# Norm scales between two expert layers: from POOL's power to a DVE bit guess with Newton rounds

## The chip, the core and the metric

One core of one Trainium2 chip runs the program. The metric is the device time of one execution in microseconds, taken over a few runs. Engines are named as in the profile: PE (TensorE matmul), PEld (its weight loads), DVE (VectorE), ACT (ScalarE), POOL (GpSimd), SP (SyncE, which issues DMAs).

## The reference

A residual chain of four blocks over 2048 tokens of width 128. Each block sees a layer-normed copy of `x` and adds to `x`:

```
x = x + attention(layernorm(x))          # 8 heads, all-to-all over 2048 tokens
x = x + experts_64_top6(layernorm(x))    # plus a shared expert
x = x + lookup(layernorm(x))             # gather from row 0 by computed index, weighted, times W_out
x = x + experts_8_top2(layernorm(x))
layernorm(x) = (x - mean) / sqrt(var + 1e-5)
```

The change concerns the last two layer norms: those of the lookup block and of the second expert block.

## The kernel before

Tokens lie on the 128 partitions in 16 tiles of 128; four tiles are a chunk (`NC` = 4 chunks of 512 tokens). Attention runs first (until about 412 us), then the 64 experts of the first layer over pairs of slot tiles (until about 597 us), whose rows land in DRAM (`y_scratch`). What follows, up to about 810 us, is the stretch between the two expert layers, and the 39 tiles of the second expert layer close the program.

In the stretch between, POOL gathers the expert rows: 16 tiles x 6 choices = 96 indirect DMAs into `GB` (`gathers`, L1378), in order, at most two in flight (`IN_FLIGHT`); each place of `GB` is used once, so gathers never wait for DVE. DVE combines the six rows of a tile with their weights (`combined`, L1779 to L1782: product, sum, add to `X`, norm statistics). When a chunk's four tiles are combined, `moments_of` (L1787) makes mean and variance; POOL's `chunk_scale` (L1386, L1388) makes 1 / sqrt(var + eps) for the four tiles as an addition and a power; DVE's `scaled` (L1794) writes the normed rows `XN`; PE transposes them (`chunk_turned`, L832), ACT copies them out (L1172), and PE computes the lookup's offsets (L842) and later the router of the second layer (L851).

Each chunk is scaled twice: once for the lookup ("moments2", "xn2_ready"), and once, after the lookup has been added to `X` (`looked_up`), for the router ("moments3", "xn3_ready"). The order on DVE is written out by hand: chunk q's lookup is scaled together with chunk q-1's router, and combining of chunk q+1 is put between the steps of the lookup (`lookup_index`, `filled`, `looked_up`). So there is one lookup scale alone (chunk 0), then three pairs of a router and a lookup scale, and one router scale alone (chunk 3). In the last pair the lookup of chunk 3 goes ahead of the router of chunk 2.

POOL has an order of its own: all 24 gathers of chunk 0, then for each further chunk six gathers, the scales, and 18 gathers. After the gathers come the scatters of normed rows to the second layer's slots (`chunk_dispatch`, L1396, eight a chunk) with the last scales between them. POOL works this list in order, so a scale waits for the gathers or scatters ahead of it, and a scale whose moments are not there holds those behind it. `scaled` waits for the semaphore `rstd_chunk`, counted over all scales of the program.

On DVE `step(...)` issues an instruction and makes the engine wait until it has finished, where the next one reads what it wrote.

Of the kernel before, what the change touches and what calls it, by code (L numbers as in the profile page):

```python
# [17 lines left out]
NC = T // CH  # L18
# [6 lines left out]
EPS = 1e-5  # L25
# [8 lines left out]
NYP = 4  # L34
I1 = 512
ROUND = 1.5 * 2.0 ** 23
XW = P + 1 + E1
TILES1 = (T * TOP1 + E1 * (P - 1)) // P
BLOCKS1 = E1 * T // P
# [87 lines left out]
def build(nc, a, out):  # L127

    f32, bf16, f32r, i32 = mybir.dt.float32, mybir.dt.bfloat16, mybir.dt.float32r, mybir.dt.int32
    ALU, ACT, AX = mybir.AluOpType, mybir.ActivationFunctionType, mybir.AxisListType  # L130
# [4 lines left out]
    y0_dram = nc.dram_tensor("y0_scratch", (2 * PAIRS0, P, P), f32, kind="Internal").ap()  # L135
    slots_dram = nc.dram_tensor("slots_scratch", (BLOCKS1 + 1, P, XW), f32, kind="Internal").ap()
    sums_dram = [nc.dram_tensor(f"sums_scratch{i}", (T + P, P), f32, kind="Internal").ap() for i in range(2)]

    ctx = ExitStack()
    with ctx:  # L140
        def sb(name, shape, dt=f32, stack=ctx):
            return stack.enter_context(nc.sbuf_tensor(name, shape, dt))
# [3 lines left out]
        def sem(name):  # L146
            if name not in sems:
                sems[name] = ctx.enter_context(nc.semaphore(name))
            return sems[name]
# [4 lines left out]
        X = sb("X", [P, NT, P])  # L154
        XN = sb("XN", [P, NT, XW])
        XT = sb("XT", [P, T])
        TQ = sb("TQ", [P, CH])
        stats = sb("stats", [P, NT, 6])
        moments = sb("moments", [P, NT, 2])
        rstd = sb("rstd", [P, NT])  # L160
        half = sb("half", [P, NT])
# [9 lines left out]
        gw1 = sb("gw1", [P, E1])  # L171
        padrow = sb("padrow", [P, XW])
        sc = sb("sc", [P, NT, E0])
# [100 lines left out]
        lmax = sb("lmax", [P, 4, 8], f32, lk)  # L274
# [29 lines left out]
        sparse = ExitStack()  # L304
        XG = [sb(f"XG{i}", [P, XW], f32, sparse) for i in range(NXG)]
        XTT = [sb(f"XTT{i}", [P, P], f32, sparse) for i in range(2)]
# [18 lines left out]
        TURN_OF_LOOKUP = (0, 2, 4, 5)  # L325
        TURN_OF_ROUTER = (1, 3, 6, 7)
# [7 lines left out]
        NS = len(SUBS)  # L334
# [900 lines left out]
        def _(pool):  # L1235
            gp = nc.gpsimd
# [142 lines left out]
                                          bass.IndirectOffsetOnAxis(ap=slotc[:, t, k:k + 1], axis=0)).then_inc(  # L1379
                                              sem(f"gathered{g % IN_FLIGHT}"), 16)  # L1380

            def chunk_scale(n, name, q):

                t = slice(4 * q, 4 * q + 4)
                pool.wait_ge(sem(name), q + 1)
                gp.tensor_scalar(rstd[:, t], moments[:, t, 1], EPS, None, ALU.add).then_inc(sem("var_chunk"), 1)  # L1386
                pool.wait_ge(sem("var_chunk"), NS + n + 1)
                gp.tensor_tensor(rstd[:, t], rstd[:, t], half[:, t], ALU.pow).then_inc(sem("rstd_chunk"), 1)  # L1388

            def chunk_dispatch(q, first=0, last=4):  # L1390

                pool.wait_ge(sem("rows_ready"), q + 2)
# [7 lines left out]
            gathers(0, 0, 4 * TOP0)  # L1400
            for q in range(1, NC):
                gathers(q, 0, TOP0)
                if q >= 2:
                    chunk_scale(TURN_OF_ROUTER[q - 2], "moments3", q - 2)
                chunk_scale(TURN_OF_LOOKUP[q - 1], "moments2", q - 1)
                gathers(q, TOP0, 4 * TOP0)
            pool.wait_ge(sem("padded"), 48)
            chunk_dispatch(0, 0, 2)
            chunk_scale(TURN_OF_LOOKUP[NC - 1], "moments2", NC - 1)
            chunk_scale(TURN_OF_ROUTER[NC - 2], "moments3", NC - 2)  # L1410
            chunk_dispatch(0, 2, 4)
            chunk_dispatch(1)
            chunk_dispatch(2)
            chunk_scale(TURN_OF_ROUTER[NC - 1], "moments3", NC - 1)
            chunk_dispatch(3)
            pool.wait_ge(sem("x_kept"), 16 * NC)

# [10 lines left out]
        def _(dve):  # L1428
            v = nc.vector
            TS_, TT, STT = v.tensor_scalar, v.tensor_tensor, v.scalar_tensor_tensor  # L1430
# [10 lines left out]
            def step(ins):  # L1441

                dve.wait_ge(sem("dve_step"), marked(ins))
# [171 lines left out]
            for u in range(N_PAIRS):  # L1615
# [3 lines left out]
                rnd, c, g, half, n, hp = pair_of(u)  # L1619
# [161 lines left out]
                step(TT(X[:, t, :], X[:, t, :], routed[:, :], ALU.add))  # L1781
                step(v.bn_stats(stats[:, t, :], X[:, t, :]))  # L1782

            def moments_of(q, name):

                for t in range(4 * q, 4 * q + 4):
                    last = v.bn_aggr(moments[:, t, :], stats[:, t, :])  # L1787
                last.then_inc(sem(name), 1)

            def scaled(n, q, name):  # L1790

                dve.wait_ge(sem("rstd_chunk"), NC + NS + n + 1)
                for t in range(4 * q, 4 * q + 4):
                    last = TS_(XN[:, t, 0:P], X[:, t, :], moments[:, t, 0:1], rstd[:, t:t + 1], ALU.subtract, ALU.mult)  # L1794
                last.then_inc(sem(name), 1)

            def lookup_index(q):
# [16 lines left out]
                TS_(ng, off, -1.0, None, ALU.is_le)  # L1814
                step(TS_(idx, mag, 300.0, ROUND, ALU.min, ALU.add))
                step(STT(adj, idx, ROUND, mag, ALU.subtract, ALU.is_gt))
                step(STT(mag, idx, ROUND, adj, ALU.subtract, ALU.subtract))
                step(TS_(adj, mag, -2.0, float(P), ALU.mult, ALU.add))
# [6 lines left out]
                v.reciprocal(lmax[:, :, :], lmax[:, :, :])  # L1825
                step(TS_(mag, mag, ROUND, None, ALU.add))
                TT(wt, wt, lmax[:, :, :].unsqueeze(3).to_broadcast([P, 4, 8, PT]), ALU.mult)
                step(TS_(TS[:, t, 32:64], mag, ROUND, None, ALU.subtract))
                STT(TS[:, t, 0:32], TS[:, t, 32:64], -16.0, idx, ALU.mult, ALU.add).then_inc(sem("ts_ready"), 1)
# [80 lines left out]

            for i in range(4):
                combined(0, i)
            moments_of(0, "moments2")
            step(v.memset(over[:, :, 0:1], 1.0))
            for q in range(NC - 1):
                if q >= 1:
                    scaled(TURN_OF_ROUTER[q - 1], q - 1, "xn3_ready")
                scaled(TURN_OF_LOOKUP[q], q, "xn2_ready")
                if q >= 1:
                    router1_logits(q - 1)  # L1920
                combined(q + 1, 0)
                if q >= 1:
                    router1_chosen(q - 1)
                lookup_index(q)
                if q >= 1:
                    router1_slots(q - 1)
                combined(q + 1, 1)
                if q == 0:
                    lookup_tables()
                if q < NC - 2:  # L1930
                    filled(q)
                    combined(q + 1, 2)
                    looked_up(q)
                    moments_of(q, "moments3")
                    combined(q + 1, 3)
                    moments_of(q + 1, "moments2")
                else:
                    filled(q, lambda: combined(NC - 1, 2))
                    combined(q + 1, 3)
                    moments_of(q + 1, "moments2")  # L1940
                    looked_up(q)
                    moments_of(q, "moments3")
            scaled(TURN_OF_LOOKUP[NC - 1], NC - 1, "xn2_ready")
            scaled(TURN_OF_ROUTER[NC - 2], NC - 2, "xn3_ready")
            lookup_index(NC - 1)
# [1 line left out]
            router1_chosen(NC - 2)  # L1947
            filled(NC - 1, lambda: router1_slots(NC - 2))
            looked_up(NC - 1)
            moments_of(NC - 1, "moments3")  # L1950
            scaled(TURN_OF_ROUTER[NC - 1], NC - 1, "xn3_ready")
            router1_logits(NC - 1)
            router1_chosen(NC - 1)
# [106 lines left out]
```

## Time and profile before

| | us |
|---|---|
| median of 3 runs | 944.89 (939.5 to 947.52) |
| the profiled execution, its own time | 947.36 |
| its span, first to last instruction | 945.6 |
| busy PE / DVE / ACT / POOL in the span | 695.9 / 641.1 / 451.1 / 441.5 |

The profile is one execution. Busy time is the time in which an engine worked on instructions; register, semaphore and DMA-issuing instructions are not counted. A row of a timeline gives start, length, engine, line and operation, and in brackets how long the engine stood idle before it and what ended that. The page's 40 slices, of 23.6 us each, give busy tenths:

```profile
PE   4799999889988987864898999103353462599992
...
DVE  5899998889888987773566664127678974144442
...
POOL 4230002542153224463666677467766654255552
```

### The profile page before, as it was taken

How to read it: one execution, taken by the hardware profiler on the slowest of the kernel's cores; microseconds unless marked ns; L12 is line 12 of the kernel's file. 1: busy time of each engine (PE TensorE's matmuls, PEld its weight loads, DVE VectorE, ACT ScalarE, POOL GpSimd, SP SyncE). 2: the span in 40 equal slices, each digit the busy share in tenths (PEclk: the TensorE clock that was granted, in tenths of full speed). 3: DMA queues.
4: the chain of work that ended last, by engine and by line, in shares of the span. 5: the costliest groups of instructions: out<-in, count | busy, mean ns of one | idle time of the engine just before them, and what ended most of it. 6: DMA issues, size and time to landing. Idle time of an engine off the chain costs nothing.

```text
span 945.6 us, 17392 instructions
## 1 busy us (share of the span) xinstructions
PE 695.9 (74%) x5944; PEld 411.6 (44%) x5945; DVE 641.1 (68%) x1333; ACT 451.1 (48%) x620; POOL 441.5 (47%) x674
## 2 busy tenths in 40 slices
PE   4799999889988987864898999103353462599992
PEld 3322232222222222342788999102123131599991
DVE  5899998889888987773566664127678974144442
ACT  4788888778877875610333444101010110355650
POOL 4230002542153224463666677467766654255552
PEclk9999999999999999977999999655555555699997
DMA  7999999999997001070677566211112111133336
GB/s 231 309 270 312 312 270 310 311 285 297 302 311 312 1 12 38 21 172 28 188 233 227 153 171 165 56 42 42 50 45 53 50 43 39 39 50 49 50 48 148
DMA packets 83479, 142.91 MB, mean 151 GB/s; under 512 B 10736, under 2 KB 75728, under 8 KB 81888
## 3 DMA queue, kind: packets, MB, share of 16 engines
q1 hardware_dynamic: 57744, 118.07, 42.4%
q0 software_dynamic: 12784, 17.40, 8.1%
q10 hardware_dynamic: 12864, 6.33, 2.4%
q8 instruction: 49, 0.80, 0.4%
q14 instruction: 38, 0.31, 0.1%
HBM read 116.57 MB, written 101.34 MB: 230 GB/s over the span
## 4 chain that ended last, share of the span: by engine, by line
PE 54%; DMA 12%; DVE 11%; ACT 7%; issue 7%; POOL 4%; another core or an unknown queue 3%; SPq 2%; POOLq 0%; DVEq 0%; ACTq 0%
PE PS L640 12%; PE PS L625 8%; PE PS L972 7%; DMA GB<-y_scratch,slotc 7%; PE PS L614 7%; ACT PB L1106 4%; PE PS L982 3%; DMA XP<-slots_scratch 3%; PE PS L808 3%; PE PS L795 3%; PE PS L797 3%; POOL slots_scratch L1396 2%; PE PS L783 2%; DVE routed L1780 1%
## 5 line engine op out<-in xcount | busy, mean ns | idle before, releaser
L1618 DVE TENSOR_SCALAR PS<-PS 128x1024 f32<-128x1024 f32 x244 | 291.7, 1229 | 36.7 <-PE PS L614 23.1
L1106 ACT ACTIVATE PB<-PS 128x1024 f32<-128x1024 f32 x224 | 226.5, 1026 | 59.7 <-PE PS L625 54.4
L640 PE MATMUL PS<-PB,VS 128*32 128x256 f32 x2048 | 165.1, 395 | 0.0
L1320 POOL DMA_INDIRECT slots_scratch<-XN,slot x96 | 93.0, 969 | 69.5 <-ACT PB L1106 39.0
L614 PE MATMUL PS<-QS,KP 64*128 64x512 bf16 (+1 forms) x576 | 99.5, 361 | 29.8 <-ACT PB L1106 18.4
L1378 POOL DMA_INDIRECT GB<-y_scratch,slotc x96 | 97.1, 1011 | 51.6 <-DMA GB<-y_scratch,slotc 34.2
L625 PE MATMUL PS<-QM,KP 64*128 64x512 bf16 (+1 forms) x576 | 100.7, 365 | 3.6 <-DVE PS L1618 3.4
L1422 POOL DMA_INDIRECT sums_scratch<-YO,XG x39 | 60.7, 1557 | 59.9 <-DVE YO L1987 58.7
L972 PE MATMUL PS<-XTT,WB 128*128 128x128 f32 x624 | 78.0, 280 | 0.1
L972 PEld LDWEIGHTS PS<-XTT,WB 128*128 128x128 f32 x624 | 74.6, 196 | 0.4 <-issue 0.4
L832 PE MATMUL PS<-CF,XN 128*128 128x128 f32 x32 | 8.9, 434 | 89.3 <-DVE XN L1794 89.3
L625 PEld LDWEIGHTS PS<-QM,KP 64*128 64x128 bf16 x576 | 25.1, 93 | 105.9 <-issue 54.0
L640 PEld LDWEIGHTS PS<-PB,VS 128*32 128x32 f32 x2048 | 40.8, 108 | 67.3 <-issue 67.0
L1361 POOL COPY WQ<-W0GU 128x192 f32 x160 | 55.8, 349 | 27.5 <-issue 22.9
L1172 ACT COPY XT<-PS 128x512 f32<-128x512 f32 x8 | 4.7, 586 | 125.5 <-PE PS L832 125.5
L1328 POOL TENSOR_TENSOR X<-X,TQ 128x256 f32<-128x256 f32 x7 | 5.1, 726 | 120.3 <-DVE TQ L1548 120.3
L614 PEld LDWEIGHTS PS<-QS,KP 64*128 64x128 bf16 x576 | 26.0, 94 | 77.4 <-ACT PB L1106 54.9
L1980 DVE COPY XTT<-PS 128x128 f32<-128x128 f32 x39 | 11.4, 292 | 68.2 <-PE PS L960 68.2
L1161 ACT ACTIVATE SP<-PS 96x256 f32<-96x256 f32 x80 | 30.4, 380 | 45.0 <-PE PS L797 45.0
L1219 ACT COPY WB<-W1GU 128x1024 f32 x39 | 40.7, 1046 | 22.7 <-PE PS L972 14.9
L1138 ACT COPY YP<-PS 128x256 f32<-128x256 f32 x80 | 29.8, 373 | 40.9 <-PE PS L808 40.8
L1724 DVE COPY XQ<-PS 128x256 f32<-128x256 f32 x54 | 22.8, 425 | 35.6 <-PE PS L783 35.6
(289 smaller groups left out, 1332.5 us busy)
## 6 DMA issues: line engine op xcount, KB each, us to landing
y_scratch<-YP SPq DMA_DIRECT2D x80, 128.0 KB, 2.1
slots_scratch<-slots_scratch SPq DMA_DIRECT2D x1, 8768.0 KB, 33.2
W0GU<-in_w0gu SPq DMA_DIRECT2D x1, 6144.0 KB
XP<-slots_scratch SPq DMA_DIRECT2D x80, 64.0 KB, 2.6
XP<-slots_scratch ACTq DMA_DIRECT2D x80, 64.0 KB, 2.7
W1GU<-in_w1gu SPq DMA_DIRECT2D x8, 512.0 KB, 4.0
W0D<-in_w0d SPq DMA_DIRECT2D x1, 3072.0 KB
XG<-slots_scratch SPq DMA_DIRECT2D x39, 68.5 KB
```

The lines of the kernel that those rows point to most:

```text
L614: last = mm(o, keys, QS[g][r, x], start=first, stop=True, skip_group_check=not first)
L625: last = mm(o, keys, QM[g][r, x], start=False, stop=True, skip_group_check=True)
L640: last = mm(PS[32 * j:32 * j + 32, at:at + HALF], VS[:, n, g * HG + j, :], PB[u // 2 % 3][:, 2 * (j % 2) + j // 2, q], start=(n == 0 and h ...
L972: last = mm(PS[:, at + k * P:at + (k + 1) * P], WB[j % 2][:, w], XTT[j % 2][:, :], start=True, stop=True)
L1106: A(PB[u // 2 % 3][:, 2 * hp:2 * hp + 2, :], pair_banks(u).rearrange("p (j q) -> p j q", j=2), ACT.Exp).then_inc(sem("exp_done"), 1)
L1161: A(SP2[i % 2][:, 0:2 * P], PS[0:H0, (2 + i % 2) * BANK:(2 + i % 2) * BANK + 2 * P], ACT.Silu).then_inc(sem("pair_silu"), 1)
L1219: nc.scalar.copy(WB[j % 2][:, :], W1GU[:, ds(expert, 1), :].squeeze(1)).then_inc(sem("w_placed"), 1)
L1320: gp.indirect_dma_start(slots0_dram.rearrange("b p d -> (b p) d"), bass.IndirectOffsetOnAxis(ap=slot0[:, t, k:k + 1], axis=0), XN[:, t, 0: ...
L1361: gp.tensor_copy(WQ[j % 6][:, :], W0GU[:, ds(expert, 1), :].squeeze(1)).then_inc(sem("wq_ready"), 1)
L1378: gp.indirect_dma_start(GB[:, t, k, :], None, y0_dram.rearrange("b p d -> (b p) d"), bass.IndirectOffsetOnAxis(ap=slotc[:, t, k:k + 1], ax ...
L1422: gp.indirect_dma_start(sums_dram[j % 2][:, :], bass.IndirectOffsetOnAxis(ap=XG[j % NXG][:, P:P + 1].bitcast(i32), axis=0), YO[j % 4][:, : ...
L1618: TS_(pair_banks(u), pair_banks(u), 4.0, 0.0, ALU.mult, ALU.max).then_inc(sem("relu_done"), 1)
```

## The change

On POOL `chunk_scale` and its eight calls go; POOL only gathers and scatters in this stretch. On DVE `moments_of` waits for its own last instruction instead of signalling POOL, and `scaled` computes the reciprocal root itself: variance plus eps, a first guess from the float's bits read as an integer (times -0.5 plus a constant, written back as an integer), and three Newton rounds of three instructions, on 4 numbers in each of 128 partitions. The scratch is `lmax`, which DVE alone writes and reads. The earlier norms of the program keep their power on POOL.

```diff
--- before.py
+++ after.py
@@ -34,6 +34,7 @@
 NYP = 4
 I1 = 512
 ROUND = 1.5 * 2.0 ** 23
+ROOT_GUESS = float(0x5F3759DF)
 XW = P + 1 + E1
 TILES1 = (T * TOP1 + E1 * (P - 1)) // P
 BLOCKS1 = E1 * T // P
@@ -1379,14 +1380,6 @@
                                           bass.IndirectOffsetOnAxis(ap=slotc[:, t, k:k + 1], axis=0)).then_inc(
                                               sem(f"gathered{g % IN_FLIGHT}"), 16)
 
-            def chunk_scale(n, name, q):
-
-                t = slice(4 * q, 4 * q + 4)
-                pool.wait_ge(sem(name), q + 1)
-                gp.tensor_scalar(rstd[:, t], moments[:, t, 1], EPS, None, ALU.add).then_inc(sem("var_chunk"), 1)
-                pool.wait_ge(sem("var_chunk"), NS + n + 1)
-                gp.tensor_tensor(rstd[:, t], rstd[:, t], half[:, t], ALU.pow).then_inc(sem("rstd_chunk"), 1)
-
             def chunk_dispatch(q, first=0, last=4):
 
                 pool.wait_ge(sem("rows_ready"), q + 2)
@@ -1400,18 +1393,12 @@
             gathers(0, 0, 4 * TOP0)
             for q in range(1, NC):
                 gathers(q, 0, TOP0)
-                if q >= 2:
-                    chunk_scale(TURN_OF_ROUTER[q - 2], "moments3", q - 2)
-                chunk_scale(TURN_OF_LOOKUP[q - 1], "moments2", q - 1)
                 gathers(q, TOP0, 4 * TOP0)
             pool.wait_ge(sem("padded"), 48)
             chunk_dispatch(0, 0, 2)
-            chunk_scale(TURN_OF_LOOKUP[NC - 1], "moments2", NC - 1)
-            chunk_scale(TURN_OF_ROUTER[NC - 2], "moments3", NC - 2)
             chunk_dispatch(0, 2, 4)
             chunk_dispatch(1)
             chunk_dispatch(2)
-            chunk_scale(TURN_OF_ROUTER[NC - 1], "moments3", NC - 1)
             chunk_dispatch(3)
             pool.wait_ge(sem("x_kept"), 16 * NC)
 
@@ -1781,15 +1768,22 @@
                 step(TT(X[:, t, :], X[:, t, :], routed[:, :], ALU.add))
                 step(v.bn_stats(stats[:, t, :], X[:, t, :]))
 
-            def moments_of(q, name):
+            def moments_of(q):
 
                 for t in range(4 * q, 4 * q + 4):
                     last = v.bn_aggr(moments[:, t, :], stats[:, t, :])
-                last.then_inc(sem(name), 1)
+                step(last)
 
             def scaled(n, q, name):
 
-                dve.wait_ge(sem("rstd_chunk"), NC + NS + n + 1)
+                t = slice(4 * q, 4 * q + 4)
+                var, root, left_over = (lmax[:, i, 0:4] for i in range(3))
+                step(TS_(var, moments[:, t, 1], EPS, None, ALU.add))
+                step(TS_(root.bitcast(i32), var.bitcast(i32), -0.5, ROOT_GUESS, ALU.mult, ALU.add))
+                for i in range(3):
+                    step(STT(left_over, root, -0.5, root, ALU.mult, ALU.mult))
+                    step(TT(left_over, left_over, var, ALU.mult))
+                    step(STT(rstd[:, t] if i == 2 else root, left_over, 1.5, root, ALU.add, ALU.mult))
                 for t in range(4 * q, 4 * q + 4):
                     last = TS_(XN[:, t, 0:P], X[:, t, :], moments[:, t, 0:1], rstd[:, t:t + 1], ALU.subtract, ALU.mult)
                 last.then_inc(sem(name), 1)
@@ -1910,7 +1904,7 @@
 
             for i in range(4):
                 combined(0, i)
-            moments_of(0, "moments2")
+            moments_of(0)
             step(v.memset(over[:, :, 0:1], 1.0))
             for q in range(NC - 1):
                 if q >= 1:
@@ -1931,15 +1925,15 @@
                     filled(q)
                     combined(q + 1, 2)
                     looked_up(q)
-                    moments_of(q, "moments3")
+                    moments_of(q)
                     combined(q + 1, 3)
-                    moments_of(q + 1, "moments2")
+                    moments_of(q + 1)
                 else:
                     filled(q, lambda: combined(NC - 1, 2))
                     combined(q + 1, 3)
-                    moments_of(q + 1, "moments2")
+                    moments_of(q + 1)
                     looked_up(q)
-                    moments_of(q, "moments3")
+                    moments_of(q)
             scaled(TURN_OF_LOOKUP[NC - 1], NC - 1, "xn2_ready")
             scaled(TURN_OF_ROUTER[NC - 2], NC - 2, "xn3_ready")
             lookup_index(NC - 1)
@@ -1947,7 +1941,7 @@
             router1_chosen(NC - 2)
             filled(NC - 1, lambda: router1_slots(NC - 2))
             looked_up(NC - 1)
-            moments_of(NC - 1, "moments3")
+            moments_of(NC - 1)
             scaled(TURN_OF_ROUTER[NC - 1], NC - 1, "xn3_ready")
             router1_logits(NC - 1)
             router1_chosen(NC - 1)
```

## Rows read from the trace of the kernel before

**Rows 1.** Windows: stretch, length, busy PE, PEld, DVE, ACT, POOL; clock, DMA, GB/s.

```profile
599.10:683.70 84.60, 15.78 (x47) 8.02 (x48) 41.06 (x94) 4.51 (x7) 59.10 (x60) 0.50 0.17 45
683.70:809.90 126.20, 56.39 (x230) 31.52 (x229) 89.17 (x308) 16.20 (x29) 80.08 (x84) 0.53 0.16 46
```

**Rows 2.** The chain of waits, 595 to 815 us: its summary by line.

```profile
by line: DMA GB<-y_scratch,slotc 29.5%; issue 14.5%; POOL slots_scratch L1396 6.8%; DVE routed L1780 5.3%; DVE GB L1779 3.4%; POOL rstd L1388 2.9%; POOL GB L1378 2.7%; PE PS L851 2.2%; DVE XN L1794 2.2%; PE PS L902 1.9%; PE PS L832 1.5%; DV
```

**Rows 3.** The waits of DVE, 640 to 815 us (total, times, longest).

```profile
DVE XN L1794 <- POOL rstd L1388: 17.8, 6, 6.2
```

**Rows 4.** Timeline of DVE, chunks 0 and 1: start, length, instruction, idle before.

```profile
640.29 0.38 DVE L1787 BATCH_NORM_AGGREGATE moments<-stats 128x2 f32<-128x6 f32 x4
...
646.09 1.19 DVE L1794 TENSOR_SCALAR XN<-X,moments,rstd 128x128 f32<-128x128 f32 x4 [5.34 <-POOL rstd L1388]
...
656.14 0.96 DVE L1779 TENSOR_TENSOR GB<-GB,wtok 128x768 f32<-128x768 f32 x1
...
676.83 0.38 DVE L1787 BATCH_NORM_AGGREGATE moments<-stats 128x2 f32<-128x6 f32 x4
...
682.34 1.11 DVE L1794 TENSOR_SCALAR XN<-X,moments,rstd 128x128 f32<-128x128 f32 x4 [5.14 <-POOL rstd L1388]
...
683.68 1.25 DVE L1794 TENSOR_SCALAR XN<-X,moments,rstd 128x128 f32<-128x128 f32 x4 [0.23 <-POOL rstd L1388]
```

**Rows 5.** Timeline of POOL around its first scales.

```profile
643.62 0.95 POOL L1378 DMA_INDIRECT GB<-y_scratch,slotc  x1 [0.57 <-DMA GB<-y_scratch,slotc]
...
646.18 1.08 POOL L1378 DMA_INDIRECT GB<-y_scratch,slotc  x1 [0.20 <-issue]
...
653.50 0.95 POOL L1378 DMA_INDIRECT GB<-y_scratch,slotc  x1 [0.56 <-DMA GB<-y_scratch,slotc]
...
679.95 0.95 POOL L1378 DMA_INDIRECT GB<-y_scratch,slotc  x1 [0.40 <-DMA GB<-y_scratch,slotc]
...
683.83 1.09 POOL L1378 DMA_INDIRECT GB<-y_scratch,slotc  x1 [0.18 <-issue]
```

**Rows 6.** Timeline of DVE where chunks 2 and 3 are scaled.

```profile
719.79 0.38 DVE L1787 BATCH_NORM_AGGREGATE moments<-stats 128x2 f32<-128x6 f32 x4
...
721.68 1.24 DVE L1794 TENSOR_SCALAR XN<-X,moments,rstd 128x128 f32<-128x128 f32 x4 [0.48 <-POOL rstd L1388]
...
755.93 0.38 DVE L1787 BATCH_NORM_AGGREGATE moments<-stats 128x2 f32<-128x6 f32 x4
...
757.78 1.25 DVE L1794 TENSOR_SCALAR XN<-X,moments,rstd 128x128 f32<-128x128 f32 x4 [0.47 <-POOL rstd L1388]
...
761.85 0.42 DVE L1804 TENSOR_TENSOR OL<-PS,bol 128x256 f32<-128x256 f32 x1 [2.81 <-issue]
...
783.32 0.38 DVE L1787 BATCH_NORM_AGGREGATE moments<-stats 128x2 f32<-128x6 f32 x4
...
789.87 1.11 DVE L1794 TENSOR_SCALAR XN<-X,moments,rstd 128x128 f32<-128x128 f32 x4 [6.17 <-POOL rstd L1388]
```

**Rows 7.** Timeline of DVE: its smallest instructions, each waiting for the one before.

```profile
423.81 0.15 DVE L1691 TENSOR_TENSOR tcol<-CF,tcol 128x2 f32<-128x2 f32 x1
424.00 0.16 DVE L1692 SCALAR_TENSOR_TENSOR tcol<-tcol 128x2 f32<-128x2 f32 x1
424.20 0.38 DVE L1693 TENSOR_SCALAR tcol<-tcol 128x2 f32<-128x2 f32 x1
...
693.00 0.18 DVE L1894 RECIPROCAL rmax<-rmax 128x4 f32<-128x4 f32 x1
693.22 0.19 DVE L1895 TENSOR_TENSOR XN<-pm,rmax 128x32 f32<-128x32 f32 x1
```

**Rows 8.** Timeline of DVE (L1828, twice) and of POOL: where both engines meet.

```profile
655.67 0.22 DVE L1828 TENSOR_SCALAR TS<-ix 128x128 f32<-128x128 f32 x1
...
697.89 0.36 DVE L1828 TENSOR_SCALAR TS<-ix 128x128 f32<-128x128 f32 x1
...
656.30 1.61 POOL L1378 DMA_INDIRECT GB<-y_scratch,slotc  x1 [0.53 <-DMA GB<-y_scratch,slotc]
```

## The prediction

> **What bounds the kernel now.** I read the page first: its 40 slices show TensorE and DVE nearly full up to 600 us and TensorE full again after 820, with no engine full between. The change touches only that middle stretch, so I went on to the windows of it, the chain of waits through it, the waits of DVE, and the timelines of DVE and POOL where a chunk is scaled. The windows [rows 1] split it at 684 us. Before, POOL is busy 59.1 of 84.6 us and DVE only 41.1; after, DVE is busy 89.2 of 126.2 us. So the gathers set the pace first, and DVE with its round trips to TensorE afterwards. The chain [rows 2] says the same: its largest item is the landing of gathers (29.5%), then come DVE's own lines, POOL's scatters, and 2.9% of POOL's power instruction, the thing that is removed. DVE stood still before its norm for 17.8 us in 6 waits on that power [rows 3]. This sum is the tempting gain, and it has to be split by place, because most of each wait is the gathers or scatters that are queued ahead of the scale on POOL: the scale itself opens a pause of only 1.6 us between two gathers [rows 5].
>
> **The price of one scale on DVE.** The new code has eleven instructions of 128x4 in a row: two one-tensor ones, three multiplications of two tensors, six fused ones, each waiting for the one before. The trace of before has no such chain of eleven, but it has its like in 128x2: 0.15 and 0.16 us long, and 0.19 and 0.20 us from one start to the next (at 424 us [rows 7]). At 128x4 and 128x32 a reciprocal takes 0.18 and the next starts 0.22 later (at 693 us [rows 7]). So 2 x 0.20 + 3 x 0.19 + 6 x 0.20 = 2.17, and 0.03 for the first hand-over: S = 2.2 us from the end of the moments to the start of the norm. The lower bound is 2.0 (0.18 a step: the shortest row and its hand-over). The upper one is 2.7: eleven times 0.22 is 2.42, and both one-tensor instructions may be stretched as L1828 was, from 0.22 to 0.36 us while POOL built descriptors [rows 8], which is 0.3 more. I take 2.2, from the nearest shape.
>
> **Place by place.** There are eight scales: one alone (chunk 0's lookup), three pairs of a router and a lookup scale, one alone at the end. The four norm instructions behind a scale keep their 1.1 to 1.25 us.
>
> *Chunk 0's lookup* (moments end 640.67, norm 646.09 [rows 4]). DVE will norm at about 643, 3 us sooner, but that is not what counts: the next combine waits for gathers. Combine 1 of chunk 1 starts at 656.14 [rows 4], 2.6 us after its last gather was issued at 653.50 [rows 5], with DVE busy up to it. Both arms arrive together, so the gain is the smaller one, that of the gathers. POOL's gap around this scale is 644.57 to 646.18 = 1.6 us, where the idle before a gather is otherwise 0.4 to 0.6 [rows 5]: 1.1 us earlier (bounds 1.0 and 1.2). DVE's 3 us hide behind the landing of the gathers.
>
> *First pair* (router 0, lookup 1). Moments end 677.21, the second norm ends 684.93: 7.72 us, of which DVE waits 5.1 and 0.2 for POOL [rows 4], since gathers up to 679.95 stand ahead of the scales [rows 5]. Afterwards this takes 2 S + 1.11 + 1.25 = 6.76. The moments now end with a wait of their own, 0.1 us by estimate (at most the group's 0.38 [rows 4]). With the 1.1 from above: -1.1 + 0.1 + 6.76 - 7.72 = -1.96 us so far. POOL's gathers go on without their pause of 2.93 us [rows 5], so from here on they are further ahead of DVE than before, and nobody waits for them. That is why the saved POOL time earns nothing more.
>
> *Second pair* (router 1, lookup 2). Here POOL had answered almost at once: moments end 720.17, the second norm ends 722.92 [rows 6], 2.75 us. Now 6.76 + 0.1 = 6.86: +4.11 us. *Third pair* (lookup 3, router 2): 756.31 to 759.03, 2.72 us [rows 6]; now 6.86: +4.14 us. In both, TensorE transposes both normed chunks, in order, before the products that DVE waits for: the index step at 761.85 stands 2.8 us behind the second norm [rows 6]. So the time of both scales is on the path.
>
> *Last scale* (router 3). Moments end 783.70, norm at 789.87: 6.17 us of waiting [rows 6], as POOL issues eight scatters before it. Now S = 2.2: -3.97 us. The last eight scatters follow the slots as before, and POOL is free by then.
>
> Sum: -1.96 + 4.11 + 4.14 - 3.97 = +2.3 us, in general 7 S - 13.1. It is nothing at S = 1.87. All behind it (scatters, expert tiles, stores) shifts whole. The scales issue no DMA, and the queue of SP is not touched. The profiled execution took 947.36 us, so it would take 949.7; it lies 2.5 above the median of the runs, 944.89, and the forecast for the median is 944.89 + 2.3 = 947.2 us.
>
> **A rule weighed.** A gather issued beside the 0.96 us product of two tensors took 1.61 us instead of 0.95 [rows 4, 5, 8], so such an instruction can hold POOL. The Trainium skill says this in GPSIMD Engine Reference, "Key points": POOL shares its SBUF interfaces with VectorE and contends with instructions that read two SBUF inputs or run in a two-port mode. Nine of the eleven new ones read two tensors. By the rule POOL could be held for all of them, 9 x 0.16 = 1.4 us at the first scale, the only one where gathers still matter, and the sum would be +3.7 instead of +2.3; by the row a gather waits for one instruction to end, and these last 0.16, which is nothing. I stay with +2.3.
>
> **Rivals.**
> *Faster: eleven short steps cost DVE less than one power cost POOL.* POOL's scale holds it 1.6 us with its gap. If DVE took half, S = 0.8, the sum is 7 x 0.8 - 13.1 = -7.5: 937.4 us. It gains from S below 1.87 on, that is below 0.17 us a step (11 x 0.167 + 0.03). Against it: no dependent step in the trace goes below 0.19 from start to start [rows 7], however small. GPSIMD Engine Reference in the Trainium skill says under "Key points" that DVE is structurally about twice as fast at elementwise work; by that rule the scale would cost DVE 0.8 us. Chance 0.05.
>
> *Faster by cover: half of each pair hides.* TensorE could take the first normed chunk while DVE scales the second, and the 2.8 us that DVE waits behind each pair would shrink. One S in each of the last two pairs would then cost nothing: 2.3 - 4.4 = -2.1, 942.8 us. For it: the transpose of the first does start earlier. Against it: the product and index step wait for the second norm, and TensorE's queue is in order. Chance 0.08.
>
> *Slower by over 1%: each step collides with POOL.* If all eleven are stretched to about 0.32 us from start to start, as L1828 was [rows 8] and the 128x2 one at 424.20 (0.38 [rows 7]), S = 3.5 and the sum is +11.4: 956.3 us. It passes 1% (9.4 us) from S = 3.2 on, 0.29 a step, in the pairs at 720 and 756 us, where POOL still issues gathers and scatters. Against it: both stretched rows are one-tensor instructions, two in eleven. Chance 0.07.
>
> **How the numbers follow.** Forecast 0.80, rivals 0.05, 0.08, 0.07. The forecast's own bounds are 7 x 2.0 - 13.1 = +0.9 and 7 x 2.7 - 13.1 = +5.8: 945.8 to 950.7 us. Medians of few runs scatter too (939.5 to 947.52 here), and the cover rival ends at 942.8, so the range goes from 942.5 to 952.0. About 1% is what a measurement of this kernel tells from no change. The forecast (+0.2%) and the cover rival lie within it, the first rival (-0.8%) mostly: faster 0.03, same 0.89, slower 0.08.
>
> **What would show it.** In the changed profile POOL has no power there, and gathers run without the 1.6 and 2.9 us pauses, ending some 6 us sooner. DVE shows eleven instructions before each norm: 2.2 us from moments to norm. The second norm of the first pair ends about 2 us sooner than before, those of the second and third pair about 2 and 6 us later, and the last norm starts some 2 later. The first expert tile's products move by the same. The sum is wrong if a step is not 0.2 us, if DVE still waits for gathers after 684 us, or if the 2.8 us behind the pairs shrink.

## The result, and the profile after

| | before | after |
|---|---|---|
| median of the runs, us | 941.77 (11 runs, 937.69 to 947.52) | 950.99 (11 runs, 945.76 to 968.22) |
| ratio after / before | | 1.0095, 95% interval 1.0066 to 1.0125 |
| profiled execution, its time and span, us | 947.36, 945.6 | 950.04, 948.0 |

The changed kernel is slower by some 9 us (6.2 to 11.8 by the interval). The forecast was +2.3 us. The run of 968.22 us was in a slower state (granted clock 0.846, the others 0.849 or more), and the ratio leaves it out. That the time itself, 950.99, lies inside the range of 942.5 to 952.0 owes something to luck: the three runs shown ahead of the prediction had a higher median than the eleven above. The direction was right, and a term of several microseconds was missing.

The two spans differ by only 2.4 us, because what lies ahead of the first gather, which the change doesn't touch, took 599.13 us before and 596.11 after in these two executions. So I count from the first gather. From there to the start of the last scatter it is 209.84 us before and 214.73 after (+4.9), and to the end of the span 346.47 and 351.89 (+5.4).

The windows of the stretch after, cut at the same two places as [rows 1] (columns: length, busy PE, PEld, DVE, ACT, POOL; clock, DMA, GB/s):

```profile
596.10:678.60 82.50, 16.05 (x50) 7.80 (x50) 46.95 (x126) 5.09 (x8) 56.31 (x56) 0.53 0.18 46
678.60:811.80 133.20, 56.30 (x226) 32.05 (x226) 97.97 (x363) 15.61 (x28) 72.16 (x73) 0.50 0.15 43
```

Against [rows 1] the first part is 2.1 us shorter, as DVE takes on 5.9 us of work beside gathers that set the pace. The second is 7.0 us longer: DVE has 8.8 us more to do and POOL 7.9 us less, and here DVE sets the pace.

The price of a scale is read from DVE's timeline where chunk 0 is scaled (start, length, instruction):

```profile
636.91 0.38 DVE L1774 BATCH_NORM_AGGREGATE moments<-stats 128x2 f32<-128x6 f32 x4
...
637.52 0.17 DVE L1781 TENSOR_SCALAR lmax<-moments 128x4 f32<-128x4 f32 x1
637.72 0.17 DVE L1782 TENSOR_SCALAR lmax<-lmax 128x4 int32<-128x4 int32 x1
637.93 0.17 DVE L1784 SCALAR_TENSOR_TENSOR lmax<-lmax 128x4 f32<-128x4 f32 x1
638.12 0.16 DVE L1785 TENSOR_TENSOR lmax<-lmax 128x4 f32<-128x4 f32 x1
...
639.55 0.16 DVE L1786 SCALAR_TENSOR_TENSOR rstd<-lmax 128x4 f32<-128x4 f32 x1
639.75 1.11 DVE L1788 TENSOR_SCALAR XN<-X,moments,rstd 128x128 f32<-128x128 f32 x4
```

Eleven steps, 0.19 to 0.21 us from start to start: 639.75 - 637.52 = 2.23 us, where the prediction had S = 2.2. The norms of the first and second pair and of the last router show the same:

```profile
672.70 0.38 DVE L1774 BATCH_NORM_AGGREGATE moments<-stats 128x2 f32<-128x6 f32 x4
...
678.61 1.11 DVE L1788 TENSOR_SCALAR XN<-X,moments,rstd 128x128 f32<-128x128 f32 x4
...
714.62 0.38 DVE L1774 BATCH_NORM_AGGREGATE moments<-stats 128x2 f32<-128x6 f32 x4
...
720.42 1.11 DVE L1788 TENSOR_SCALAR XN<-X,moments,rstd 128x128 f32<-128x128 f32 x4
...
789.00 0.38 DVE L1774 BATCH_NORM_AGGREGATE moments<-stats 128x2 f32<-128x6 f32 x4
...
791.75 1.11 DVE L1788 TENSOR_SCALAR XN<-X,moments,rstd 128x128 f32<-128x128 f32 x4
```

From the end of the moments to the end of the second norm the two pairs take 6.64 and 6.53 us (forecast 6.86), and the last norm follows its moments by 2.37 us, where it was 6.17 [rows 6].

The third pair is another picture. The same view, where chunk 3's lookup and chunk 2's router are scaled:

```profile
754.73 0.38 DVE L1774 BATCH_NORM_AGGREGATE moments<-stats 128x2 f32<-128x6 f32 x4
...
755.82 0.16 DVE L1785 TENSOR_TENSOR lmax<-lmax 128x4 f32<-128x4 f32 x1
756.99 0.17 DVE L1786 SCALAR_TENSOR_TENSOR lmax<-lmax 128x4 f32<-128x4 f32 x1 [1.01 <-DVE lmax L1785]
757.19 0.16 DVE L1784 SCALAR_TENSOR_TENSOR lmax<-lmax 128x4 f32<-128x4 f32 x1
757.38 0.16 DVE L1785 TENSOR_TENSOR lmax<-lmax 128x4 f32<-128x4 f32 x1
758.42 0.16 DVE L1786 SCALAR_TENSOR_TENSOR lmax<-lmax 128x4 f32<-128x4 f32 x1 [0.87 <-DVE lmax L1785]
759.13 0.16 DVE L1784 SCALAR_TENSOR_TENSOR lmax<-lmax 128x4 f32<-128x4 f32 x1 [0.55 <-DVE lmax L1786]
759.82 0.16 DVE L1785 TENSOR_TENSOR lmax<-lmax 128x4 f32<-128x4 f32 x1 [0.53 <-DVE lmax L1784]
...
763.42 1.11 DVE L1788 TENSOR_SCALAR XN<-X,moments,rstd 128x128 f32<-128x128 f32 x4
767.34 0.42 DVE L1798 TENSOR_TENSOR OL<-PS,bol 128x256 f32<-128x256 f32 x1 [2.81 <-PE PS L843]
```

Four times DVE stands still between two steps, for 1.01 + 0.87 + 0.55 + 0.53 = 2.96 us. The releaser named is the step before, which had ended long ago. The steps themselves are hardly stretched (0.16 to 0.17 us each, one of 0.24): DVE is not slow, it doesn't start. The index step still stands 2.8 us behind the second norm, as in [rows 6].

What POOL did meanwhile, by its timeline:

```profile
736.51 1.24 POOL L1379 DMA_INDIRECT GB<-y_scratch,slotc  x1 [0.51 <-DMA GB<-y_scratch,slotc]
738.05 1.00 POOL L1389 DMA_INDIRECT slots_scratch<-XN,slot  x1 [0.31 <-issue]
...
757.91 0.96 POOL L1389 DMA_INDIRECT slots_scratch<-XN,slot  x1 [0.30 <-issue]
781.15 0.96 POOL L1389 DMA_INDIRECT slots_scratch<-XN,slot  x1 [22.28 <-DVE slot L1903]
```

It issues the 16 scatters of chunks 0 and 1 without a gap, one each 1.3 us, and then waits 22 us for the slots of chunk 2. Before, the two scales stood between them, and the scatters came as 4 and 12. The timeline of POOL before:

```profile
751.68 0.97 POOL L1396 DMA_INDIRECT slots_scratch<-XN,slot  x1 [0.31 <-issue]
754.04 0.24 POOL L1386 TENSOR_SCALAR rstd<-moments 128x4 f32<-128x4 f32 x1 [1.39 <-issue]
...
756.71 1.04 POOL L1388 TENSOR_TENSOR rstd<-rstd,half 128x4 f32<-128x4 f32 x1
757.93 1.08 POOL L1396 DMA_INDIRECT slots_scratch<-XN,slot  x1 [0.18 <-issue]
```

Before, DVE had two such pauses, both near the end of those twelve: 1.02 us ahead of 770.80, and 0.58 us ahead of 775.24, where PE's product had ended at 774.26.

### The profile page after: what moved, and what is told of

It is laid out like the page before. It is cut to its first block, busy times and chain, and to the rows that moved or that the text cites. A ratio compares the mean times of both kernels' runs of the same rounds, so it can differ in the third digit from the quotient of the medians.

```text
span 948.0 us, 17463 instructions
## 1 busy us (share of the span) xinstructions
PE 694.0 (73%) x5944; PEld 409.0 (43%) x5945; DVE 655.8 (69%) x1421; ACT 450.9 (48%) x620; POOL 429.7 (45%) x658
## 4 chain that ended last, share of the span: by engine, by line
PE 52%; DMA 16%; DVE 9%; ACT 8%; issue 7%; POOL 3%; another core or an unknown queue 3%; SPq 2%; POOLq 0%; DVEq 0%; ACTq 0%
PE PS L641 12%; DMA GB<-y_scratch,slotc 11%; PE PS L626 9%; PE PS L973 7%; PE PS L615 7%; ACT PB L1107 4%; DMA XP<-slots_scratch 4%; PE PS L983 3%; PE PS L809 3%; PE PS L796 2%; PE PS L798 2%; PE PS L784 1%; POOL GB L1379 1%; ACT PS L1102 1%
## 5 line engine op out<-in xcount | busy, mean ns | idle before, releaser
L1321 POOL DMA_INDIRECT slots_scratch<-XN,slot x96 | 92.7, 966 | 71.3 <-ACT PB L1107 39.0
L1974 DVE COPY XTT<-PS 128x128 f32<-128x128 f32 x39 | 11.4, 292 | 69.0 <-PE PS L961 69.0
L1389 POOL DMA_INDIRECT slots_scratch<-XN,slot x32 | 32.2, 1006 | 41.9 <-DVE slot L1903 31.2
```

Of the source, the lines that this page charges most:

```text
L1321: gp.indirect_dma_start(slots0_dram.rearrange("b p d -> (b p) d"), bass.IndirectOffsetOnAxis(ap=slot0[:, t, k:k + 1], axis=0), XN[:, t, 0: ...
L1389: gp.indirect_dma_start(slots_dram.rearrange("b p c -> (b p) c"), bass.IndirectOffsetOnAxis(ap=slot[:, t, k:k + 1], axis=0), XN[:, t, :], ...
```

## The experiments

All ratios are against the kernel before on the same chip; the first four runs are of one chip, e3 to e9 of another. "Stretch" is first gather to start of the last scatter, in the profiled run (209.84 and 209.70 us in two runs of the kernel before); "pauses" are DVE's late starts around the scatters of chunks 0 and 1 (in e5_two_rounds PE's), and "ahead" are those beside the gathers and the first scatter.

| run | ratio | 95% interval | stretch | scatters of chunks 0, 1 | pauses |
|---|---|---|---|---|---|
| r1_before_again | one run, 939.83 us | | 209.70 | 4, 12 | 0.9 |
| r1_after_again | 1.0068 | 1.0039 to 1.0096 | 215.30 | 16 | some 3 |
| e1_one_chain | 1.0009 | 0.9970 to 1.0047 | 208.75 | 16 | 2.8 |
| e2_pool_pairs | 0.9966 | 0.9936 to 0.9995 | 204.92 | 4, 12 | 0.9 |
| e3_late_store | 1.0081 | 1.0058 to 1.0105 | 219.62 | 16 | 5.9, and 1.5 ahead |
| e4_forty_more | 1.0098 | 1.0062 to 1.0134 | 224.33 | 16 | 10.9, and 0.6 ahead |
| e5_two_rounds | 1.0023 | 0.9997 to 1.0050 | 208.98 | 16 | 1.7 |
| e6_pool_pairs_one_chain | 0.9909 | 0.9879 to 0.9939 | 202.26 | 4, 12 | 1.1 |
| e7_scatters_later | 1.0040 | 1.0022 to 1.0059 | 213.08 | 8, 8 | 0.6 ahead |
| e8_forty_scatters_later | one run, 948.07 us | | 211.96 | 8, 8 | none |
| e9_one_chain_scatters_later | 0.9973 | 0.9945 to 1.0001 | 205.08 | 8, 8 | none |

**Both kernels once more.**

> The kernel before once more, for a second profile of it. In the two profiles at hand the stretch from the first gather to the last scatter took 209.8 us before and 214.7 after (+4.9), of which 2.0 are the eleven steps as priced (S = 2.2) and 3.0 are four pauses of DVE between dependent steps of the third pair (1.01, 0.87, 0.55, 0.53 us). The measured ratio asks for +9. Theory: the profiled run before was slow in the first expert layer (its first gather at 599.1, against 596.1 after); here the first gather starts near 596 and the stretch again takes 209.8 within 1 us. Rival: the first layer is really slower before the change by 3 us; then it starts near 599 again, and the change cost more than 9 somewhere behind.

> The changed kernel once more. Theory (steps and pauses): first gather near 596, stretch 214.7 within 1 us, with pauses between dependent steps of a scale adding 2 to 4 us again, wherever they fall. Rival (the pauses were chance): the steps stand 0.2 apart in all eight scales, the stretch takes about 212 and the time lies some 3 us lower than in the profile at hand. Ratio to the kernel before: 1.0095 again by the first, some 1.005 by the second.

The kernel before takes 209.70 us from the first gather once more, and its first gather comes at 592.30 us, so the 599.13 of the first profile was that execution's own. Here the change costs 0.7%, 6.4 us. The pauses stand again in the third pair, from 746.0 to 750.6 us, beside 16 scatters from 727.4 to 747.3. From the end of the moments to the first norm it takes 5.22 us there and 2.2 in the other pairs.

**One chain for a pair.** The scales of a pair are computed in one chain of eleven steps on 128x8.

```diff
-            def scaled(n, q, name):
...
-                t = slice(4 * q, 4 * q + 4)
-                var, root, left_over = (lmax[:, i, 0:4] for i in range(3))
+            def rooted(t0, n):
...
+                t = slice(t0, t0 + n)
+                var, root, left_over = (lmax[:, i, 0:n] for i in range(3))
...
+                rooted(4 * max(q - 1, 0), 8 if q else 4)
...
+            rooted(4 * (NC - 2), 8)
```

> The two scales of a pair lie in neighbouring tiles and are computed in one chain of eleven steps at 128x8 instead of two at 128x4; nothing else changes. Theory (dependent steps on the path): a step at 128x8 costs what one at 128x4 does (0.2 us), each of the three pairs loses one S = 2.2 us, 6.6 us less than the changed kernel, ratio to the kernel before about 1.0025; 33 steps less also leave fewer places for pauses. Rival (the cost is that DVE's moments and norm are no longer covered by POOL, not the steps): less than 2 us is gained, ratio 1.007 or more.

A step of 128x8 lasts 0.17 us, as one of 128x4 does, so three chains of 2.2 us are saved, and the time is that of the kernel before. But a wait grew. DVE's timeline in the third pair of this run:

```profile
743.66 2.14 DVE L1791 TENSOR_SCALAR XN<-X,moments,rstd 128x128 f32<-128x128 f32 x8
751.36 0.42 DVE L1801 TENSOR_TENSOR OL<-PS,bol 128x256 f32<-128x256 f32 x1 [5.56 <-remote]
```

PE's timeline of the same run, the product that this index step takes:

```profile
746.77 1.83 PE L843 MATMUL PS<-wol,XT 128*128 128x64 f32 x8
```

PE's product is done at 748.60 and DVE takes it at 751.36, 2.8 us late, where it follows at once in the kernel after (PE's product ended at 767.31 there, the index step began at 767.34). The pause is no part of the steps: it falls on whatever stands there. The last of the 16 scatters was issued from 747.94 on.

**The scales of the last two pairs back on POOL.**

```diff
+            def chunk_scale(k, name, n, q):
...
+                if q == NC - 1:
+                    chunk_scale(1, "moments3", 1, NC - 3)
+                    chunk_scale(2, "moments2", 1, NC - 2)
...
+            chunk_scale(3, "moments2", 2, NC - 1)
+            chunk_scale(4, "moments3", 2, NC - 2)
```

> The second and third pair get their scales from POOL again, as in the kernel before; the first scale, the first pair and the last scale stay on DVE as in the changed kernel. Theory (price place by place): the second and third pair give back 4.1 us each and the pauses in them; the sum against the kernel before is -1.1 + 0.1 - 0.96 - 3.97 = -5.9 us, ratio 0.994, if POOL answers as promptly as before (2.7 us from moments to the end of the second norm). Rival (the loss is not in these two pairs, but in the code or the order as a whole): the ratio stays above 1.003.

The stretch is 4.8 us shorter than before, and the time by the ratio 3.2 us (0.5 to 6.0). The prediction's own terms for the places that stay on DVE give -1.96 - 3.97 = -5.9, so by the stretch the two together hold within 1.1 us. POOL's scales stand between the scatters again, and no pause shows in the pairs; one of 0.9 us stands ahead of 760.55, where the last of the twelve scatters had begun at 757.63.

**A store taken away from the pauses.** In both profiles of the kernel after, SP stores a chunk of X near the pauses. Here the store of chunk 2 waits for chunk 3's lookup.

```diff
-                sp.wait_ge(sem("x_lookup"), q + 1)
+                sp.wait_ge(sem("x_lookup"), NC if q == NC - 2 else q + 1)
```

> The changed kernel, but SP stores chunk 2's rows of X only after chunk 3 is looked up, some 35 us later; nothing waits for that store until the scatters of the second layer. In both profiles of the changed kernel DVE pauses 2.7 to 3.0 us in the first scale of the third pair, 2 us after SP issued that store. Theory A (the store's burst delays what DVE needs for its next instruction): the pauses are gone from the third pair, the stretch from first gather to last scatter falls from 215.0 to about 212. Theory B (the place in DVE's instruction stream decides): the pauses stay where they are, at 2.5 to 3 us, stretch 215.

The pauses did not go; the theory of the store fell. Nor did they stay, as its rival had it: they left the third pair and came together before an instruction ahead of it. DVE's timeline in this run:

```profile
749.88 0.38 DVE L1774 BATCH_NORM_AGGREGATE moments<-stats 128x2 f32<-128x6 f32 x4
756.13 1.16 DVE L1858 SCALAR_TENSOR_TENSOR X<-cw,PS,X 128x128 f32<-128x128 f32 x4 [5.87 <-issue]
```

The product of PE that it takes, from PE's timeline:

```profile
747.82 0.99 PE L928 MATMUL PS<-CF,PR 128*128 128x1 f32 x4
```

Its input from PE was there at 748.81 and nothing else was missing, yet it started at 756.13. The last of 16 scatters began at 752.63.

**Forty small clears more.** They stand behind the first combine of chunk 0, where gathers hide them, and shift every later instruction by 40 places in DVE's stream.

```diff
-            for i in range(4):
+            combined(0, 0)
+            for i in range(40):
+                step(v.memset(lmax[:, 3, 0:1], 0.0))
+            for i in range(1, 4):
```

> The changed kernel with forty clears of one column on DVE after the first combine, each waiting for the one before, where DVE waits 5.8 us for gathers anyway; they cost about 0.1 us each, so that they are covered, and they move all later DVE instructions by forty places. Theory B (the place in the instruction stream decides): the pauses leave the first scale of the third pair and show up some forty instructions earlier, or fall where DVE waits anyway; the time changes by up to 3 us either way. Theory A (the store decides): the pauses stay at the third pair, 2.5 to 3 us, and nothing else changes.

The pauses left the third pair, as a place in the stream would have it, but they didn't shrink. DVE's timeline in this run:

```profile
744.68 0.75 DVE L1841 SCALAR_TENSOR_TENSOR AW<-PS,CF,WE 128x512 f32<-128x512 f32 x1 [3.80 <-issue]
...
745.95 0.68 DVE L1848 TENSOR_TENSOR PR<-PS,AW 128x512 f32<-128x512 f32 x1
753.77 0.69 DVE L1848 TENSOR_TENSOR PR<-PS,AW 128x512 f32<-128x512 f32 x1 [7.14 <-remote]
```

PE's last product ahead of them, from PE's timeline:

```profile
740.33 1.06 PE L918 MATMUL PS<-OH,BD 128*64 128x512 f32 x1
```

The first and the last of the 16 scatters, from POOL's timeline:

```profile
730.83 1.00 POOL L1389 DMA_INDIRECT slots_scratch<-XN,slot  x1 [0.31 <-issue]
...
749.96 0.96 POOL L1389 DMA_INDIRECT slots_scratch<-XN,slot  x1 [0.30 <-issue]
```

PE had delivered by 741.4, and DVE stood still for 3.80 + 7.14 = 10.9 us. What the five runs with 16 scatters in a row had in common up to here: DVE runs dry in the second half of that run and is free 1.9 (the first profile of after), 3.3, 3.4, 3.5 and 3.8 us after the last scatter began. How much it loses depends on what stands there. This became the third theory: not the place in the stream, but the long unbroken run of scatters.

**Two Newton rounds.** Eight steps in place of eleven; the root is less exact.

```diff
-                for i in range(3):
+                for i in range(1, 3):
```

> Two Newton rounds instead of three (the result of the root is less exact): eight steps instead of eleven in every scale. The sum has seven scales on the path (7 S - 13.1). Theory (steps on the path): S falls by 0.59, the time by 7 x 0.59 = 4.1 us against the changed kernel, and by more if pauses go with the steps; ratio to the kernel before 1.002 to 1.004. Rival (pauses, not steps, make up most of the loss): less than 2 us is gained from the steps and the profile shows as much pause as before.

The norm follows the moments by 1.82 us in chunk 0 (2.46 in the kernel after). The time comes to within 0.5% of the kernel before: the cost follows the number of steps, and the pause is shorter too. It falls on PE this time: DVE's second norm of the third pair ended at 760.29, and PE began to transpose it at 762.00.

**POOL for the late pairs, one chain for the first.** The edit of e2_pool_pairs, and the first pair in one chain of 128x8.

```diff
+                if q <= 1:
+                    rooted(0, 4 + 4 * q)
...
+            rooted(4 * (NC - 1), 4)
```

> The second and third pair on POOL, as in the run that did that; the first pair in one chain of eleven steps at 128x8 on DVE; the first and the last scale on DVE. By the price of a step this is 2.2 us less than the run with both scales of the first pair in chains of their own: ratio to the kernel before 0.9943 (0.9966 there). Rival (the gathers set the pace of the first pair again once DVE is that quick): less than 1 us is gained, ratio 0.996.

This beats both kernels: by the ratio it takes 8.6 us less than the kernel before (5.8 to 11.4); the medians are 933.16 and 942.76.

**The run of scatters broken in two.** This is the test of the third theory: POOL waits ahead of chunk 1's scatters until the third pair is normed, and nothing else changes against the kernel after.

```diff
+            pool.wait_ge(sem("xn3_ready"), NC - 1)
             chunk_dispatch(1)
```

> The changed kernel, but POOL waits for the third pair's normed rows before it issues chunk 1's eight scatters; it stands still for over 20 us after them in the changed kernel, so nothing waits for them. What the runs so far showed: neither the store (its delay left pauses of 7 us) nor the place in the stream (forty more instructions: pauses of 11 us) explains the pauses, but in all of them DVE starves while POOL issues sixteen scatters back to back, 1.27 us apart, and is free again about 2 to 4 us after the last one. The kernel before issues four, then its scales, then twelve, and DVE paused there by 1.0 us or not at all. Theory C (a long run of scatters without a break starves DVE): the pauses in the third pair are gone, the stretch from first gather to last scatter falls from 215 to about 212, and the ratio to the kernel before from 1.007 to 1.0095 down to some 1.003 to 1.006. Rival (pauses belong to the eleven-step chains themselves): 2.7 to 3 us of pauses stay.

> The kernel with forty more DVE instructions, whose pauses before the third pair came to 11 us, with chunk 1's scatters behind the third pair's normed rows. Theory C: the 11 us are gone, the stretch falls from 224.3 to about 212. Rival (place in the instruction stream): pauses of several us stay, stretch above 218.

> One chain for each pair, and chunk 1's scatters later. In the run with one chain DVE's index step behind the third pair came 5.6 us after the norm instead of 2.8, so 2.8 us of starving hid there. Theory C: it comes 2.8 us after, the stretch falls from 208.8 to about 206, and the ratio to the kernel before from 1.0009 to about 0.998. Rival (the 5.6 us are something of that chain): no change, 1.001.

The third pair runs clean. POOL's timeline of e7_scatters_later, the end of chunk 0's scatters and the start of chunk 1's:

```profile
747.91 0.96 POOL L1389 DMA_INDIRECT slots_scratch<-XN,slot  x1 [0.30 <-issue]
762.44 0.96 POOL L1389 DMA_INDIRECT slots_scratch<-XN,slot  x1 [13.57 <-DVE XN L1789]
```

DVE's timeline of the same run, third pair:

```profile
755.25 0.38 DVE L1775 BATCH_NORM_AGGREGATE moments<-stats 128x2 f32<-128x6 f32 x4
...
757.85 1.11 DVE L1789 TENSOR_SCALAR XN<-X,moments,rstd 128x128 f32<-128x128 f32 x4
...
761.05 1.11 DVE L1789 TENSOR_SCALAR XN<-X,moments,rstd 128x128 f32<-128x128 f32 x4
...
764.97 0.42 DVE L1799 TENSOR_TENSOR OL<-PS,bol 128x256 f32<-128x256 f32 x1 [2.81 <-issue]
```

Moments to end of second norm takes 6.53 us, as in the second pair of the kernel after. The strongest evidence is e8_forty_scatters_later, though it is one run: the same forty clears that stood in a stretch of 224.33 us cost nothing when the run is broken, 211.96 us and no pause. One thing these runs leave open: POOL stands idle for 13.57 us while the third pair is normed, so they show that the pauses need scatters beside them; that the length of the run matters rests on comparing runs of 8, 12, 16 and 24, below. Only small pauses stay in e7 (0.18 and 0.46 us at about 733), ahead of the scatters, beside gathers. Comparing e9 with e7, both without the long run, gives the price of three chains on the path: 213.08 - 205.08 = 8.0 us in the profiles, 947.14 - 941.54 = 5.6 in the medians, where 3 x 2.2 = 6.6 was to be expected.

**What came late.** The trace also records the updates of semaphores, though some are missing. In the third pair of the kernel after, the updates that the four late steps waited for are recorded 0.98, 0.84, 0.53 and 0.51 us after the end of the step that made them, against 0.01 us at the steps that are not late, and each late step begins 0.02 to 0.03 us after the record. In e1_one_chain the update for PE's product is recorded 2.74 us after its end (ends of products are modelled in a profile), in e5_two_rounds the one for DVE's norm 1.67 us after. So the engine was not slow to start: the word that its input was ready came late, to PE as well as to DVE. Whether it was sent late or carried late is not shown.

**The same in a stretch that the change doesn't touch.** Ahead of the first expert layer POOL issues 24 scatters in a row, in every kernel here. In the profile of the kernel before the first of them begins at 407.1 us. Its timeline around the last:

```profile
422.72 2.05 PE L750 MATMUL PS<-wshd,HP 96*128 96x128 f32 x16 [0.84 <-DVE HP L1660]
424.61 3.60 PE L739 MATMUL PS<-XT,wshg 128*96 128x512 f32 x8
...
436.30 0.96 POOL L1320 DMA_INDIRECT slots_scratch<-XN,slot  x1 [0.31 <-issue]
440.94 0.69 DVE L1665 TENSOR_TENSOR X<-X,PS 128x512 f32<-128x512 f32 x1 [16.37 <-remote]
440.98 1.08 ACT L1131 ACTIVATE SP<-PS 96x512 f32<-96x512 f32 x2 [19.33 <-remote]
```

DVE adds a product that PE ended at 424.77, and ACT takes one that PE ended by 428.21; the code makes neither wait for POOL or a DMA. Yet DVE begins 16.2 us and ACT 12.8 us after that, and the updates that release them are recorded at 440.92 and 440.96 us. In all 13 profiles DVE stands still for 12.9 to 17.7 us there; in 12 of them it starts again 4.5 to 4.9 us after the last scatter began. So the effect is not DVE's alone, the change did not create it, and it grows with the run: nothing beside 8 scatters, 0.9 to 1.6 us beside 12, 1.7 to 10.9 beside 16, some 16 beside 24.

## Why the prediction came out as it did

| place: end of the second norm (last scale: start of the norm), from the first gather, against before | forecast, us | profile, us |
|---|---|---|
| chunk 0 and first pair | -1.96 | 83.61 after, 85.80 before: -2.2 |
| second pair | +4.11 | from -2.2 to +1.6: +3.8 |
| third pair | +4.14 | from +1.6 to +8.5: +6.9 |
| last scale | -3.97 | from +8.5 to +4.9: -3.6 |
| sum | +2.3 | +4.9 |

**What bounds the kernel** was read too broadly: the page before shows one slice between 600 and 820 us with a 9 for DVE, the one from 733 to 756 us, up to the start of the third pair. The forecast did put DVE on the path there.

**The price of a scale** was right: 2.2 us, eleven steps at 0.2. (That no dependent step goes below 0.19 us holds within 0.01 for all but clears, which in the trace of before are followed after 0.11, as at 691.55.) With it fall the rivals of shorter steps (0.8 us) and of stretched ones (3.5 us). The rule from the Trainium skill that DVE is about twice as fast at elementwise work (GPSIMD Engine Reference, "Key points") does not carry over to this exchange: 2.23 us on DVE stand against the 1.6 us that the same scale held POOL [rows 5], since eleven dependent steps of 0.2 us stand there for one addition and one power, and their time does not fall with the width (128x8 takes what 128x4 does).

**What hides and what doesn't** was right. Gathers run without pauses and end 6.9 us sooner (some 6 were forecast), the first pair gains 2, and the 2.8 us behind the pairs don't shrink, which ends the cover rival.

**Contention of the small steps with gathers** was weighed and left at nothing, and so it is: the two gathers issued beside chunk 0's chain, at 637.49 and 638.74 us, took 0.94 us each. The rule of the Trainium skill on shared SBUF interfaces (GPSIMD Engine Reference, "Key points") would, taken for all nine two-tensor steps, have added an estimated 1.4 us. Only gathers beside a 0.96 us product still took 1.6 us, as the one at 643.09.

**The step that failed** is the treatment of POOL's saved time: that the gathers "are further ahead of DVE than before, and nobody waits for them", so that it "earns nothing more", and that "the last eight scatters follow the slots as before". True of waits, and it left out what POOL's lead does to the other engines. Without the two scales among them, 16 scatters go out unbroken, and while they do, releases come late and DVE runs dry. In the profile that is 2.96 us in the third pair, and the +6.9 of that row less these is +3.9, the forecast's term. The collision rival had the right engines and the right place, but the wrong mechanism and price: steps stretched to 0.29 us and more, where in fact a few began late and of the 22 in the pair none took more than 0.24. The diff shows the scales going from between the scatters; the prediction priced only POOL's own time there. The trace of before could have told: its 24 scatters at 407 us had DVE standing for 16.4 us.

How far this goes: with the run broken (e7_scatters_later) the change costs 3.8 us (2.1 to 5.6), and the +2.3 of the prediction's sum lies inside that, near its lower end; unbroken it costs 6.4 us (3.7 to 9.0) on one chip and some 9 (6.2 to 11.8) in the runs of the result. The difference, 2.6 to 5 us, is of the size of the pauses, but the runs are not of one batch, and the intervals of the first comparison overlap; by the profiles breaking the run saves 1.7 and 2.2 us of the stretch (214.73 and 215.30 against 213.08). What is not settled is the rest up to 9: the second expert layer, from its first transposed copy to the end, took 130.2 to 132.5 us over all thirteen profiles with no order that follows the edits, which is scatter of about 1 us either way in any pair of profiles.

Also open is why a long run of scatters holds up the releases of other engines. The store of X is not the reason (e3_late_store), and a place in the stream alone is not (e8_forty_scatters_later). Nor does a fetch of instructions stand there: the nearest packets of the instruction queues begin at 729.14 and 772.02 us in the profile after, and at 717.26 and 761.94 in e4_forty_more.

## What to carry to other kernels

When work is taken off an engine that also issues DMAs, price what its issues do to the others once they come earlier and unbroken, not only whether somebody waits for them. Look in the trace of before for a stretch where they already come so. Small dependent steps cost by their number, not their width: gather the scales of two chunks in one chain before moving them. And split such a change by place: here it pays where gathers set the pace and costs where the receiving engine does, so the version that keeps POOL for the two late pairs and takes the first pair in one chain is 0.9% faster than before, while the whole change is 0.95% slower.

## What the hardware showed that I had not expected

While POOL issued indirect scatters in a long row, one in 1.3 us, other engines began instructions late whose inputs were ready. With 16 in a row it was DVE by 3.0 us in the kernel after, 5.9 in one piece in e3_late_store, 3.8 and 7.1 in e4_forty_more, and PE by 1.7 us in e5_two_rounds; with 24, DVE, ACT and PE all stood still from 429.2 to 440.9 us in the kernel before. The larger pauses came from about 10 us into the row on, and with 16 DVE was free 1.9 to 3.8 us after the last scatter began. With 12 they came to 0.9 to 1.6 us, and with 8 and 8 apart none showed beside them. Beside gathers they stayed below 0.9 us. What was late, as far as it is recorded, was the update of the semaphore: from 0.5 us (between two small steps) to 16 us (in the row of 24) after the end of the instruction that made it, where 0.01 us is usual.
